# One order change in a macaron kernel: the first gate products before the router's, the ranks' products inside the next tile's gate products, and a first scan spread over twelve tiles

## The diff under test

The first segment runs five shared tiles ahead of the routed ones, no longer six, so one more of its tiles is loaded and each routed tile comes one place earlier. The late expert weights are asked for accordingly. At the start, two chunks of the first tile's gate products come before the router's products, and four between those and the turning of the logits. The ranks' products (the counting of rows for each expert, step R2) move into the gate products of the next tile, after its fourth chunk, in all four segments. The combining of the first half and its second layernorm come one tile earlier, and the first scan is laid over twelve tiles with 2 or 3 half-states each, where it had eleven.

```diff
-ORDERS = [SHARED[0] + SHARED[1][:2] + ROUTED + SHARED[1][2:],
+ORDERS = [SHARED[0] + SHARED[1][:1] + ROUTED + SHARED[1][1:],
...
-DIRECT = [set(range(TT + 2)), {0, 1}, {0, 1}, {j for j in range(SEG_TILES) if ORDERS[3][j][0] == "shared"}]
+DIRECT = [set(range(TT + 1)), {0, 1}, {0, 1}, {j for j in range(SEG_TILES) if ORDERS[3][j][0] == "shared"}]
...
-PER_TILE = 3
+SHARES = [[2, 2, 3, 2, 3, 3, 2, 3, 3, 3, 3, 3], [2] + [3] * 10]
...
 SCHEDULE = [
-    ("N1", "P", 0), ("N2", "P", 0), ("T", "P", 0), ("R1", 0), ("start",), ("R2", 0), ("S", 0, 0), ("S", 0, 1),
-    ("tiles", 0, 6), ("N1", "P", 1), ("N2", "P", 1), ("tiles", 6, 8), ("T", "P", 1), ("tiles", 8, 9), ("R1", 1),
-    ("scored", 9, 1), ("second", 9), ("R2", 1), ("S", 1, 0), ("S", 1, 1), ("tiles", 10, S1 - 2), ("O", 0), ("G", 0),
-    ("tiles", S1 - 2, S1 - 1), ("C", 0, 0, 2), ("tiles", S1 - 1, S1), ("C", 0, 2, 3), ("first", S1), ("C", 0, 3, TT),
-    ("N1", "A", 0), ("second", S1), ("N2", "A", 0), ("first", S1 + 1), ("T", "A", 0), ("second", S1 + 1), ("X1", 0),
-    ("scan", S1 + 2, S1 + 13, 0), ("first", S1 + 13), ("Y", 0), ("N1", "P", 2), ("N2", "P", 2), ("second", S1 + 13),
+    ("N1", "P", 0), ("N2", "P", 0), ("T", "P", 0), ("start",), ("ranked", 0, 0), ("S", 0, 0), ("S", 0, 1),
+    ("second", 0), ("tiles", 1, 6), ("N1", "P", 1), ("N2", "P", 1), ("tiles", 6, 8), ("T", "P", 1), ("tiles", 8, 9), ("R1", 1),
+    ("scored", 9, 1), ("second", 9), ("ranked", 10, 1), ("decay",), ("S", 1, 0), ("S", 1, 1),
+    ("second", 10), ("tiles", 11, S1 - 3), ("O", 0), ("G", 0),
+    ("tiles", S1 - 3, S1 - 2), ("C", 0, 0, 2), ("tiles", S1 - 2, S1 - 1), ("C", 0, 2, 3), ("first", S1 - 1),
+    ("C", 0, 3, TT), ("second", S1 - 1), ("N1", "A", 0), ("N2", "A", 0), ("first", S1), ("T", "A", 0), ("second", S1),
+    ("X1", 0), ("scan", S1 + 1, S1 + 13, 0), ("first", S1 + 13), ("Y", 0), ("N1", "P", 2), ("N2", "P", 2), ("second", S1 + 13),
...
-        LATE = {3: (1, 2), 4: (3, 4), 5: (5,), 6: (6,), 7: (7,)}
+        LATE = {3: (1, 2), 4: (3, 4), 5: (5, 6), 6: (7,)}
...
-            def first(n, router=None):
+            def first(n, router=None, ranks=None):
...
                     gate_up(n + 1, free[n + 1], 0, 4)
                 if router is not None:
                     turn_logits(router)
+                if ranks is not None:
+                    rank(ranks)
...
                 elif kind == "start":
                     weights_in(E, 0)
                     weights_in(E, 1)
-                    gate_up(0, None, 0, 4)
+                    pe.wait_ge(s_xnt, 2 * NORM["P", 0] + 1)
+                    gate_up(0, None, 0, 2)
+                    score(0)
+                    gate_up(0, None, 2, 6)
                     turn_logits(0)
-                    gate_up(0, None, 4, 8).then_inc(s_gate, 1)
+                    gate_up(0, None, 6, 8).then_inc(s_gate, 1)
                     gate_up(0, None, 8, 2 * IC).then_inc(s_up, 1)
```

More of the change, by code:

```diff
@@ L112, in half_states @@
 def half_states(first, n, part):
[L114 to L118, removed]
+    share = SHARES[segment(first) - 1]
+    a, count = sum(share[:n - first]), share[n - first]
+    ahead = 0 if n == first else count - 1
+    return range(a, a + ahead) if part == 0 else range(a + ahead, a + count)
 def slot_loads(h, m):
@@ L132 @@
 SCHEDULE = [
-    ("N1", "P", 0), ("N2", "P", 0), ("T", "P", 0), ("R1", 0), ("start",), ("R2", 0), ("S", 0, 0), ("S", 0, 1),
-    ("tiles", 0, 6), ("N1", "P", 1), ("N2", "P", 1), ("tiles", 6, 8), ("T", "P", 1), ("tiles", 8, 9), ("R1", 1),
-    ("scored", 9, 1), ("second", 9), ("R2", 1), ("S", 1, 0), ("S", 1, 1), ("tiles", 10, S1 - 2), ("O", 0), ("G", 0),
-    ("tiles", S1 - 2, S1 - 1), ("C", 0, 0, 2), ("tiles", S1 - 1, S1), ("C", 0, 2, 3), ("first", S1), ("C", 0, 3, TT),
-    ("N1", "A", 0), ("second", S1), ("N2", "A", 0), ("first", S1 + 1), ("T", "A", 0), ("second", S1 + 1), ("X1", 0),
-    ("scan", S1 + 2, S1 + 13, 0), ("first", S1 + 13), ("Y", 0), ("N1", "P", 2), ("N2", "P", 2), ("second", S1 + 13),
+    ("N1", "P", 0), ("N2", "P", 0), ("T", "P", 0), ("start",), ("ranked", 0, 0), ("S", 0, 0), ("S", 0, 1),
[5 more added lines that the diff above has]
+    ("X1", 0), ("scan", S1 + 1, S1 + 13, 0), ("first", S1 + 13), ("Y", 0), ("N1", "P", 2), ("N2", "P", 2), ("second", S1 + 13),
     ("O", 1), ("G", 1), ("first", S1 + 14), ("T", "P", 2), ("second", S1 + 14), ("R1", 2),
-    ("scored", S1 + 15, 2), ("second", S1 + 15), ("R2", 2), ("S", 2, 0), ("tiles", S2 - 1, S2), ("C", 1, 0, TT), ("N1", "A", 1),
+    ("scored", S1 + 15, 2), ("second", S1 + 15), ("ranked", S2 - 1, 2), ("S", 2, 0), ("second", S2 - 1), ("C", 1, 0, TT), ("N1", "A", 1),
     ("S", 2, 1), ("tiles", S2, S2 + 1), ("N2", "A", 1), ("first", S2 + 1), ("T", "A", 1), ("second", S2 + 1), ("X1", 1),
@@ L143 @@
     ("first", S2 + 14), ("T", "P", 3), ("second", S2 + 14), ("O", 2), ("R1", 3),
-    ("scored", S2 + 15, 3), ("second", S2 + 15), ("R2", 3), ("S", 3, 0), ("S", 3, 1), ("G", 2),
-    ("tiles", S2 + 16, S3 + 6), ("C", 2, 0, TT), ("tiles", S3 + 6, S3 + 13), ("O", 3), ("G", 3),
+    ("scored", S2 + 15, 3), ("second", S2 + 15), ("ranked", S2 + 16, 3), ("S", 3, 0), ("S", 3, 1), ("G", 2),
+    ("second", S2 + 16), ("tiles", S3, S3 + 6), ("C", 2, 0, TT), ("tiles", S3 + 6, S3 + 13), ("O", 3), ("G", 3),
     ("tiles", S3 + 13, TILES - 2), ("C", 3, 0, 2), ("first", TILES - 2), ("C", 3, 2, TT), ("second", TILES - 2),
@@ L592, in rest_of_gate_up, with score, rank @@
                     gate_up(n, free[n], 8, 2 * IC).then_inc(s_up, 1)
+            def score(s):
+                pe.wait_ge(s_xnt, 2 * (NORM["P", s] + 1))
+                for d in range(KC):
+                    for t in range(TT):
+                        last = nc.tensor.matmul(bank6[t * GROUP:(t + 1) * GROUP, 0:P], wr[:, d, :],
+                                                xnt[:, d, t * P:(t + 1) * P], start=(d == 0), stop=(d == KC - 1))
+                last.then_inc(s_lg, 1)
+                held[:] = []
+            def rank(s):
+                pe.wait_ge(s_oh, s + 1)
+                banks_free()
+                flat = both[:, :, :].rearrange("p t e -> p (t e)")
+                nc.tensor.matmul(bank7[:, 0:TT * E], upper[:, :], flat, start=True, stop=True)
+                nc.tensor.matmul(bank7[:, TT * E:2 * TT * E], ones[:, :], flat, start=True,
+                                 stop=True).then_inc(s_rk, 1)
+                held[:] = [(s_rkc, s + 1)]
             def turn_logits(s):
@@ L689, in _ @@
                 elif kind == "R1":
[L690 to L706, removed]
+                    score(step[1])
                 elif kind == "start":
@@ L748, in _ @@
                 elif kind == "scored":
-                    first(step[1], step[2])
+                    first(step[1], router=step[2])
+                elif kind == "ranked":
+                    first(step[1], ranks=step[2])
                 elif kind == "second":
@@ L877, in _ @@
                     tanh(0)
-                elif kind == "R2" and step[1] == 1:
+                elif kind == "decay":
                     act.wait_ge(s_par, 48)
@@ L903, in _ @@
                     exponentials(step[2])
+                    first(step[1])
+                elif kind == "ranked":
                     first(step[1])
@@ L1075, in variance @@
                     link(ins)
+                else:
+                    link(nc.vector.bn_stats(st[:, TT - 1, :], src[:, TT - 1, :]))
                 for t in range(TT):
@@ L1184, in combine @@
                             dve.wait_ge(s_comb, TT * s + t + 1)
-                if s < 2:
+                if s < 2 and t1 < TT:
                     link(nc.vector.bn_stats(st[:, t1 - 1, :], x[:, t1 - 1, :]))
@@ L1208, in _ @@
                     copy_logits(step[1])
[L1209 to L1214, removed]
+                elif kind == "decay":
+                    dve.wait_ge(s_alog, 1)
+                    nc.vector.tensor_scalar(aneg[:, :], aneg[:, :], -1.0, None, ALU.mult).then_inc(s_aneg, 1)
+                    dve.wait_ge(s_aneg, 1)
                 elif kind == "start":
+                    copy_logits(0)
                     route_scores(0)
@@ L1258, in _ @@
                     first(step[1])
+                elif kind == "ranked":
+                    route_rows(step[2])
+                    first(step[1])
                 elif kind == "second":
```

## The computation

```python
x = x + 0.5 * ffn(layernorm(x), ...)
x = x + attn(layernorm(x), A_log, D, W_xproj)
x = x + 0.5 * ffn(layernorm(x), ...)

# ffn: 8 routed experts of width 640, top 2 of sigmoid scores, and 2 shared experts
scores = sigmoid(xt @ w_router.T)
topk_w, topk_i = top_k(scores, 2);  topk_w /= sum(topk_w)
out = sum over the two: topk_w * ((silu(xt @ wg.T) * (xt @ wu.T)) @ wd.T)
out = out + the same for both shared experts, weight 1

# attn: 16 states for each of 256 channels
x_proj = x @ W_xproj.T;  dt = softplus(x_proj[:256]);  B, C = the rest
h = exp(dt * A) * h + dt * B * x          # over the 256 positions
y = sum over states of h * C + D * x
```

## Where the time went without the edit

| what | before |
|---|---|
| median of 3 runs | 530.93 us (530.12 to 531.57) |
| the profiled execution's own time | 526.55 us |
| its span | 524.8 us |
| TensorE matmul busy | 509.9 us (97%) |
| VectorE busy | 324.4 us (62%) |
| GpSimd busy | 231.3 us (44%) |
| ScalarE busy | 158.3 us (30%) |
| granted TensorE clock | 1.00 |

### Its profile

How to read it: one execution, slowest core, us unless ns; L and a number is a source line. 1 busy time by engine, 2 the same in 40 slices (tenths; PEclk the granted TensorE clock), 3 DMA queues, 4 the chain that set the end, 5 groups by cost and what they waited for, 6 DMA issues and landing times.

```text
span 524.8 us, 11147 instructions
## 1 busy us (share of the span) xinstructions
PE 509.9 (97%) x4408; PEld 413.2 (79%) x4409; DVE 324.4 (62%) x658; ACT 158.3 (30%) x336; POOL 231.3 (44%) x208
## 2 busy tenths in 40 slices
PE   7999999999999999899999999999999999999996
PEld 6899997448988888347998889974479999954696
DVE  3742526521665999998698399999867522522225
ACT  1111121222036444453213643554431111122210
POOL 1050100220513999996445389999900650000041
PEclk9999999999999999999999999999999999999999
DMA  7967995931303455540312525545100231210022
GB/s 225 372 245 275 400 397 206 330 97 31 93 23 134 114 134 157 143 139 23 107 56 92 132 94 125 132 145 152 52 12 14 80 102 41 81 40 15 19 62 72
DMA packets 42087, 67.76 MB, mean 129 GB/s; under 512 B 5136, under 2 KB 24848, under 8 KB 42032
## 3 DMA queue, kind: packets, MB, share of 16 engines
q1 hardware_dynamic: 29280, 38.81, 25.7%
q10 hardware_dynamic: 9088, 18.09, 9.3%
q0 software_dynamic: 3664, 10.10, 6.0%
HBM read 48.76 MB, written 18.22 MB: 128 GB/s over the span
## 4 chain that ended last, share of the span: by engine, by line
PE 65%; POOL 12%; DVE 9%; issue 7%; DMA 5%; SPq 1%; POOLq 0%; ACT 0%; DVEq 0%
PE ps L516 29%; PE ps L541 13%; PE ps L531 11%; POOL region L981 8%; PE ps L554 7%; POOL xnt L995 4%; DVE ps L1062 3%; DMA bcb<-bc_rows 2%; PE ps L565 2%; DMA w_gu<-in_su 1%; PE ps L560 1%; DMA bc_rows<-hh 1%; DVE hb L1017 1%; PE ps L684 1%; DVE xres L1175 1%
## 5 line engine op out<-in xcount | busy, mean ns | idle before, releaser
L516 PEld LDWEIGHTS ps<-xt,w_gu 128*128 128x128 f32 x1360 | 156.6, 192 | 12.6 <-ACT xt L786 4.9
L516 PE MATMUL ps<-xt,w_gu 128*128 128x128 f32 x1360 | 162.3, 277 | 2.5 <-DVE xres L1032 1.5
L1017 DVE SCALAR_TENSOR_TENSOR hb<-hb,ps 128x640 f32<-128x640 f32 x68 | 55.5, 816 | 128.9 <-ACT hb L768 128.7
L541 PE MATMUL ps<-w_dn,hb 128*128 128x256 f32 x520 | 120.7, 379 | 0.0
L541 PEld LDWEIGHTS ps<-w_dn,hb 128*128 128x128 f32 x520 | 94.9, 190 | 10.8
L768 ACT ACTIVATE hb<-ps 128x640 f32<-128x640 f32 x68 | 47.5, 699 | 171.4 <-PE ps L516 157.0
L516 PEld LDWEIGHTS ps<-xnt,w_gu 128*128 128x128 f32 x720 | 82.9, 192 | 1.9 <-issue 1.2
L516 PE MATMUL ps<-xnt,w_gu 128*128 128x128 f32 x720 | 84.1, 276 | 0.2 <-DMA w_gu<-in_su 0.2
L995 POOL TENSOR_TENSOR xnt<-xnt,hh 128x512 f32<-128x512 f32 x64 | 82.6, 1293 | 1.3 <-DVE hh L1067 1.3
L1062 DVE TENSOR_TENSOR_SCAN ps<-ps,region 128x512 f32<-128x512 f32 x64 | 78.2, 1223 | 7.5 <-POOL region L981 7.4
L961 POOL DMA_INDIRECT region<-yg_rows,ypos x32 | 30.6, 956 | 109.4 <-DMA yg_rows<-ob 87.3
(11 more groups left out here) (111 smaller groups left out, 315.0 us busy)
## 6 DMA issues: line engine op xcount, KB each, us to landing
bcb<-bc_rows SPq DMA_DIRECT2D x22, 512.0 KB, 5.1
region<-bc_rows SPq DMA_DIRECT2D x10, 512.0 KB, 5.4
w_gu<-in_wg ACTq DMA_DIRECT2D x7, 640.0 KB, 8.3
w_gu<-in_wu ACTq DMA_DIRECT2D x7, 640.0 KB, 9.9
w_dn<-in_wd ACTq DMA_DIRECT2D x7, 640.0 KB, 10.9
xg<-xg_rows SPq DMA_DIRECT2D x34, 128.0 KB
yg_rows<-ob SPq DMA_DIRECT2D x20, 128.0 KB, 4.3
xg_rows<-bcb SPq DMA_DIRECT2D x1, 2176.0 KB, 14.9
```

The lines of the kernel that those rows point to most:

```text
L516: last = nc.tensor.matmul(gup(p)[:, c * P:(c + 1) * P], w_gu4[:, e, k, c * P:(c + 1) * P], x, start=(k == 0), stop=(k == KC - 1))
L541: ins = nc.tensor.matmul(outp(p), hb[:, p, c * P:(c + 1) * P], w_dn4[:, e, c, :], start=(c == 0), stop=(c == IC - 1))
L1017: nc.vector.scalar_tensor_tensor(out=h, in0=h, scalar=1.0, in1=gup(p)[:, 0:I], op0=ALU.add, op1=ALU.mult).then_inc(s_a, 1)
```

## A guess before measuring

TensorE, busy for 509.9 of 524.8 us, was taken as the bound, with only idle time to win. Terms +0.7 +1.0 +0.2 +0.3 -2.2 -0.4 summed to -0.4 us: 530.5 us, range 528.5 to 532.6 us.

## On the chip

Change in run time: +0.55%.

The kernel after takes 534.13 us (14 executions, 532.15 to 537.4), the kernel before, run beside it, 530.98 us (14 executions). The ratio is 1.0055 with a 95% interval of 1.0036 to 1.0073: the change made the kernel 0.55% slower, some 3 us.

What follows compares the result with a forecast made beforehand.

Steps and rivals of the forecast that it cites:

- the forecast's small gain: Whole kernel: the terms sum to -0.4 us, giving 530.5 us, no measurable difference.
- The start: 0.7 us lost: At the start, VectorE's choice runs about 1.25 us later; waiting for xres costs back all won and some 0.7 us more.
- A stall of 1.0 us for the first rows read back: First routed rows: asked for at about 43.05, wanted at about 44.0, landing near 45; a 1.0 us stall.
- Two transposes, 0.2 us: First segment: one more loaded tile costs two transposes, 0.2 us.
- The first scan gives 2.2 us: First scan, 200 to 222 us: a twelfth tile gives GpSimd 6.8 us more, so TensorE's 2.2 us idle time should go.
- The layernorm, now close behind the last tile, costs 0.3 us: Layernorm of the combined first half: standing close behind the last tile, it gives back 0.3 us.
- The ranks' products inside other products save 0.4 us: Ranks' products: placing them inside other products saves perhaps 0.4 us over three segments.
- the sentence on the slower side: First mixed tile: late rows delay the expert weights queued on ScalarE; it waits, ending at about 533.5 us; chance of slower 0.19.

## Afterwards

### Why the prediction was wrong

**The measured outcome.** The change made the kernel 0.55% slower (534.13 against 530.98 us); 530.5 us and no measurable difference were forecast. The main cause is that each routed tile comes one place, 6.8 us, earlier, and the transfers that feed them cannot follow. In the profile of the changed kernel that cost 4.5 us. The new tile order with its twelve-tile scan, without the new start and without the moved ranks, was as slow as the whole change: 533.59 us, ratio 1.0055. The new start and the moved ranks without the new tile order cost nothing measurable: 530.81 us, ratio 1.0001. The first of these two runs asked for the late expert weights by the old list. The whole change with the old list took 535.82 us (1.0093), 2.2 us more than without the new start and ranks. So with five tiles ahead these seem to add some 2 us; the intervals overlap, and this share is not shown.

**How the loss looks.** Seven late experts have 13.8 MB of weights (7 times 3 times 640 KB, in the profile's list of DMA issues), and the engines move some 400 GB/s, so they are busy from 44 us into the 80s. The Trainium skill, DMA: Bandwidth & Descriptors, section Where 436 GB/s comes from, gives 435 GB/s as the ceiling of the ports. The 393 to 403 GB/s that the profiles show between 60 and 86 us are near it. The same section has some 358 GB/s as what binds between HBM and SBUF. The profiles show more than that, and the measurement decides. In the kernel before, the last gate and up weights were asked for at 73.54 and landed 9.9 us later, at 83.4, and the first mixed products (the first to read all eight experts' weights) began at 89.12: nothing waited for them. Its rows, the middle one the time to landing of the last two such transfers (the larger is the last one's):

```profile
73.54 0.63 ACTq L802 DMA_DIRECT2D w_gu<-in_wu  x1
...
DMA to landing us min/median/max: 8.3/9.1/9.9
...
89.12 4.50 PE L531 MATMUL ps<-w_gu,xt 128*32 x48 [0.39 <-issue]
```

The kernel after wants them one tile earlier. It asked for two experts' weights in one go; the sixth issue held ScalarE for 5.08 us, TensorE waited 2.65 us and lost 1.87 us more at a lowered clock. At the first turning of rows behind it, it was 5.5 us behind the kernel before (4.5 us by this, 1.0 us by the start and two more transposes).

**The hold was a form, not the root.** With the old list of requests in the changed kernel the hold was gone, and TensorE waited 4.94 us at the first mixed tile for weights that landed at 87.32 (535.82 us). With the requests one step earlier the wait for weights was gone, and TensorE waited 3.59 us for the first routed tile's rows, whose scatter now shared the engines with weights (533.87 us). With the old start and ranks beside these earlier requests it waited 2.76 us for them (531.74 us, ratio 1.0039, 1.0023 to 1.0055). With the new list in the kernel before, six shared tiles ahead, nothing measurable was lost (531.24 us, ratio 1.0020, 0.9996 to 1.0043). No run had five tiles ahead and neither wait, so what the new order would bring with both transfers in time was not measured. An estimate from the profile: 531.6 less the 4.5 us is 527.1 us, against 527.6 us of the kernel before, about the forecast's small gain.

**A second, smaller cost of the order.** The first mixed tile now stands directly behind the router's products, and TensorE idles 1.23 us there, 0.32 us before, while its sequencer loads the expert's number (0.49 us for the load itself). Where all weights had landed in time the 1.20 to 1.23 us stood there too. The prediction had no term for this 0.9 us either.

**Step by step.**

- *The start: 0.7 us lost, as VectorE's choice of experts runs later and the third tile waits for xres, the first tile's result.* The mechanism was seen: TensorE waited 1.25 us for xres, and the second down products started 0.8 us later than in a second profile of the kernel before (30.57 against 29.81). With six tiles ahead it cost, together with the moved ranks, nothing measurable (ratio 1.0001, 0.9990 to 1.0011).
- *A stall of 1.0 us for the first rows read back.* It did not come. The rows were asked for at 40.88, not at 43.05. The scatter did begin later (27.34 against 26.46 and 26.32 in the two profiles of the kernel before), but halfway GpSimd waits for the first half of it to land, and that wait shrank from 4.16 and 3.27 to 2.37 us: the lateness was absorbed there, where I had carried it through. The 41.79 us from which the step reckoned were themselves 1.0 us later than in the second profile (40.76). The slack was thin even so, for with expert 1's weights beside the scatter the wait was 3.59 us.
- *Two transposes, 0.2 us.* Seen (L560 at 43.82, where before had none).
- *The first scan gives 2.2 us, TensorE's idle time beside a full GpSimd.* The right mechanism, sized too small: between the turning ahead of it and the turning of its result the kernel after took 98.20 us for one tile more, the kernel before 95.16 us; with 6.6 us for that tile the gain is 3.6 us (3.7 us against the first profile of the kernel before). The 2.2 us were only the idle records.
- *The layernorm, now close behind the last tile, costs 0.3 us.* Of that order: 0.42 us idle from 147 to 160 us.
- *The ranks' products inside other products save 0.4 us.* Not seen: putting them back ahead of the tile left the ratio at 1.0092 against 1.0093. Intervals of 1.4 to 1.7 us to either side cannot show 0.4 us, so this term stays open.
- *The step that failed: the sum held no term for the expert weights.* The late weights stood only in the sentence on the slower side, at 533.5 us, as rows that land late and push the weights, for which the first mixed tile then waits. The rows came in time and the weights were short all the same, and that cost 4.5 us of TensorE's time. A count was to be had from the trace before: the weights landed at 83.4, and the same product, moved one tile of 6.8 us ahead of its 89.12, comes at about 82.3, 1.1 us ahead of their landing. I worked out the slack of the rows in tenths of a us and that of the weights not at all.
- *The first profile of the kernel before was a quick one.* Its mixed tiles had no gaps, and its time of 526.55 us lay below all timed executions. That did not move the forecast, which was a difference, but it doubled the apparent loss between the first two profiles (6.8 us; the timed medians differ by 3.2 us).

### What to carry to other kernels

When work is moved one place earlier, list everything that it reads and when each of these lands, weights as well as the data just produced: with the transfers at 400 GB/s for 40 us, a tile's 6.8 us are 2.7 MB that are not there. If the wait vanishes at one transfer and appears at another, as in the three lists of requests tried here, suspect that the stretch is bound by the transfers, and that rearranging requests mostly chooses who waits. A wait of a few us on TensorE can cost more than its length, where the clock is low behind it: 2.65 us of idle time became 4.5 us here. And profile the unchanged kernel twice before small differences between two profiles are read.

### What the runs showed of the hardware

- An engine that asks for transfers can be held by its own requests: 18 requests of 640 KB from ScalarE within 20 us took 0.55 to 1.04 us each, the last one 5.08 us. At 400 GB/s some 6.4 MB of these 11.8 MB can have moved in the 16 us since the engines were full (47 to 63 us); that is an estimate from the windows.
- A product whose address depends on a number in memory stood 1.2 us behind the last thing that its engine had to wait for, while TensorE's sequencer loaded the number. In the three runs with the old list of weights and five tiles ahead that was the landing of the last weights (1.22, 1.21 and 1.21 us). In the changed kernel, and with the requests one step earlier, the weights had landed and it was the router's products (1.23, 1.23 and 1.20 us). Behind the ranks' products, in the kernel before, 0.39 and 0.32 us of it were seen.
- The granted clock fell behind idle times of 2.65, 3.59 and 4.94 us (to 0.50 between 72 and 74 us, to 0.74 between 46 and 50 us, and to 0.60 between 86 and 90 us).
- One kernel's executions at a granted clock of 1.00 had spans from 524.8 to 530.3 us. Gaps of 0.2 to 0.7 us at and inside the mixed tiles' products, with no semaphore waited for, are in the slower of its two profiles (0.67, 0.31 and 0.34 us) and not in the quicker one; their cause stays open.
